# Softmax attention: VectorE instead of ScalarE reads the query-and-key pieces of the odd places

### What does this kernel compute?

```python
x = x + _L0_attn_b_ref(_layernorm(x), ...)

def _L0_attn_b_ref(resid_stream, attn_mask, W_q, W_k, W_v, W_o, b_q, b_k, b_v, b_o, ln_w, ln_b):
    # 16 heads of 64, model width 128, 256 positions, 32 items
    x = layernorm(resid_stream) * ln_w + ln_b
    q = einsum('bsd,hde->bshe', x, W_q) + b_q
    k = einsum('bsd,hde->bshe', x, W_k) + b_k
    v = einsum('bsd,hde->bshe', x, W_v) + b_v
    scores = einsum('bqhe,bkhe->bhqk', q, k) * 64 ** -0.5
    pattern = softmax(where(causal, scores, -inf))
    z = einsum('bhqk,bkhe->bqhe', pattern, v)
    return einsum('bqhe,hed->bqd', z, W_o) + b_o
```

### What does the change do?

VectorE instead of ScalarE reads the pieces `q0`, `q2`, `q4`, `q5`, `q6` and `q7` out of `ps_j`, with two `tensor_scalar` instructions each and the same waits, after the maxima (and the value piece, if there is one) of the same slot in its program. `q1` and `q3`, at even places, stay with ScalarE. The arithmetic is the same.

```diff
--- before.py
+++ after.py
@@ -569,6 +569,7 @@
     PIECES = [use for use in J_USES if use and use[0] in "qv"]
     N_PIECES = len(PIECES)
     piece = {use: n for n, use in enumerate(PIECES)}
+    BY_VECTOR = [use for use in J_USES[1::2] if use and use[0] == "q"]
     with ExitStack() as ctx:
         sb = lambda name, shape, dt=F32: ctx.enter_context(nc.sbuf_tensor("soft_" + name, shape, dt))
         bank = lambda name, n=1: ctx.enter_context(nc.psum_tensor("soft_" + name, [P, 512 * n], F32))
@@ -634,7 +635,15 @@
 
         @block.vector
         def _(dve):
-            def read_v(s, u, use):
+            def read_j(s, u, use):
+                if use in BY_VECTOR:
+                    g = int(use[1])
+                    dve.wait_ge(piece_done, count(s, N_PIECES, piece[use] + 1))
+                    if begun(s - 2):
+                        dve.wait_ge(s_done, count(s - 2, PAIRS, g + 1))
+                    dve.tensor_scalar(qT[u][:, g, :], ps_j[:, 0:S], -E ** -0.5, weight["soft_bq"][:, g:g + 1], ALU.mult, ALU.add)
+                    dve.tensor_scalar(kT[u][:, g, :], ps_j[:, S:2 * S], weight["soft_bk"][:, g:g + 1], None, ALU.add).then_inc(piece_ready, 1)
+                    return
                 if use is None or use[0] != "v":
                     return
                 j, half = divmod(int(use[1]), 2)
@@ -686,9 +695,9 @@
                                 dve.tensor_tensor_reduce(probs[w][:, i, cols], src[:, i, cols], const["neg_mask"][:, cols], 1.0, NOTHING, ALU.add, ALU.min,
                                                          neg_max[w][:, i, j:j + 1]).then_inc(max_ready, 1)
                     if live(0):
-                        read_v(s, u, J_USES[2 * g])
+                        read_j(s, u, J_USES[2 * g])
                     if live(0):
-                        read_v(s, u, J_USES[2 * g + 1])
+                        read_j(s, u, J_USES[2 * g + 1])
                     if g == 4 and live(-1):
                         ln_stats(dve, tiles(residual, s + 1), stats, mv, ln_done, s + 1)
                     if g == 6 and live(-1):
@@ -704,7 +713,7 @@
                         act.wait_ge(piece_done, count(s - 1, N_PIECES))
                     act.activation(xT[:, :], ps_j[:, 0:S], ACT.Identity, bias=weight["soft_ln_b"][:, 0:1],
                                    scale=weight["soft_ln_w"][:, 0:1]).then_inc(xt_ready, 1)
-                elif use is not None and use[0] == "q":
+                elif use is not None and use[0] == "q" and use not in BY_VECTOR:
                     g = int(use[1])
                     act.wait_ge(piece_done, count(s, N_PIECES, piece[use] + 1))
                     if begun(s - 2):
```

### What does the profiler show before the change?

The page is one execution under the profiler, slowest core; times in us unless marked ns, Lnnn a source line. Parts: engine busy times, 40 slices in busy tenths (PEclk is TensorE's granted clock), DMA queues, the critical chain, the costliest instruction groups (busy, mean ns, idle before and its releaser), DMA issues. The chain is left out here.

```text
span 4352.8 us, 156200 instructions
## 1 busy us (share of the span) xinstructions
PE 3647.0 (84%) x55151; PEld 2629.1 (60%) x55151; DVE 3195.5 (73%) x11829; ACT 2312.2 (53%) x6822; POOL 1662.3 (38%) x2412
## 2 busy tenths in 40 slices
PE   5759999999999956889898899988888876777776
PEld 4636666666666644666666666666666654444544
DVE  5855555555555574999999999999999995555556
ACT  1336666666666634666666666666666641233331
POOL 1216666666666731122222222222222223333333
PEclk9979999999999997999999999999999986889986
DMA  4000000000000003212222212222212211000001
GB/s 102 0 0 1 1 0 0 0 0 0 0 0 0 1 28 59 41 36 44 46 43 42 46 34 45 45 43 42 46 36 42 45 39 51 2 0 0 0 0 39
DMA packets 347775, 108.94 MB, mean 25 GB/s; under 512 B 291256, under 2 KB 335824, under 8 KB 347216
## 3 DMA queue, kind: packets, MB, share of 16 engines
q1 hardware_dynamic: 339232, 97.35, 10.9%
q10 hardware_dynamic: 7984, 4.00, 0.4%
HBM read 54.09 MB, written 47.19 MB: 23 GB/s over the span
## 5 line engine op out<-in xcount | busy, mean ns | idle before, releaser
L628 POOL TENSOR_SCALAR soft_probs<-soft_probs,soft_inv 128x128 f32<-128x128 f32 (+1 forms) x1024 | 763.3, 763 | 408.5 <-DVE soft_inv L670 408.5
L1286 ACT COPY delta_featT<-delta_ps_f 128x512 f32<-128x512 f32 x1024 | 580.5, 617 | 401.0 <-PE delta_ps_f L1401 400.4
L726 ACT ACTIVATE soft_probs<-soft_probs,soft_neg_max 128x128 f32<-128x128 f32 (+1 forms) x1024 | 452.3, 444 | 358.6 <-DVE soft_neg_max L686 358.6
L664 DVE COPY soft_probsT<-soft_ps_t 128x768 f32<-128x768 f32 x256 | 245.1, 958 | 496.3 <-PE soft_ps_t L804 496.3
L1401 PE MATMUL delta_ps_f<-const_ident,delta_feat_k 128*128 128x128 f32 x2048 | 426.1, 290 | 113.7 <-issue 64.2
L1125 DVE SCALAR_TENSOR_TENSOR delta_feat_q<-delta_y_q 128x256 f32<-128x256 f32 x1024 | 493.0, 481 | 26.9 <-ACT delta_y_k L1312 24.2
L1132 DVE TENSOR_TENSOR delta_feat_k<-delta_y_k 128x256 f32<-128x256 f32 x1024 | 426.5, 417 | 0.0
L1401 PE MATMUL delta_ps_f<-const_ident,delta_feat_q 128*128 128x128 f32 x2048 | 396.4, 275 | 4.8 <-issue 4.8
L1386 PE MATMUL delta_ps_j<-w_delta_qkvb,delta_hT 128*128 128x512 f32 x768 | 388.4, 614 | 0.5 <-ACT delta_hT L1303 0.5
L1224 DVE TENSOR_TENSOR delta_products<-delta_solved,delta_coeff 128x31 f32<-128x31 f32 (+15 forms) x992 | 379.6, 383 | 5.4
L1222 DVE TENSOR_TENSOR delta_solved<-delta_solved,delta_products 128x31 f32<-128x31 f32 (+15 forms) x992 | 363.4, 366 | 21.6 <-issue 13.1
(11 more groups left out here) (261 smaller groups left out, 8189.3 us busy)
## 6 DMA issues: line engine op xcount, KB each, us to landing
delta_lanes<-scratch_gram SPq DMA_DIRECT2D x64, 272.0 KB, 3.8
scratch_solved<-delta_solved SPq DMA_DIRECT2D x64, 256.0 KB, 3.2
delta_inverse<-scratch_solved SPq DMA_DIRECT2D x256, 64.0 KB, 2.3
scratch_gram<-delta_gram SPq DMA_DIRECT2D x128, 68.0 KB
scratch_gram<-delta_gram SPq DMA_DIRECT2D x256, 34.0 KB, 2.1
scratch_before<-residual SPq DMA_DIRECT2D x32, 128.0 KB, 1.8
residual<-scratch_before SPq DMA_DIRECT2D x8, 512.0 KB, 10.6
scratch_after<-residual SPq DMA_DIRECT2D x256, 16.0 KB, 1.5
```

Source lines behind the costliest of these rows:

```text
L628: pool.tensor_scalar(probs[w][:, i, cols], probs[w][:, i, cols], inv[w][:, i, j:j + 1], None, ALU.mult).then_inc(probs_ready, 1)
L726: mm = act.activation(probs[w][:, i, cols], probs[w][:, i, cols], ACT.Exp, scale=-1.0, bias=neg_max[w][:, i, j:j + 1], accum_out=sums[w][: ...
L1286: act.copy(featT[i][:, :, :].rearrange("p n (c s) -> p c n s", c=2)[:, :, :, 0:L], ps_f[i][:, :].rearrange("p (c n s) -> p c n s", c=2, s= ...
```

### How fast was the old version?

| what | value |
|---|---|
| time before, median of 3 runs (lowest, highest) | 4355.89 us (4354.19, 4356.24) |
| the profiled execution: its own time, its span | 4354.6 us, 4352.8 us |
| busy over the whole span | PE 84%, PEld 60%, DVE 73%, ACT 53%, POOL 38% |
| busy in 700 to 1300 us, inside the softmax stage | PE 570.36 us of 600, PEld 386.71, DVE 341.59, ACT 371.35, POOL 401.38 |
| granted TensorE clock in that stretch | 1.00 of full speed |
| from one item's first job to the next one's (999.97 to 1037.90 us) | 37.93 us |

### Did it help?

About level: a run takes 0.19% less time than it did.

| | before | after |
|---|---|---|
| time, median of 16 runs (lowest) | 4355.51 us (4351.56) | 4345.68 us (4343.16) |
| ratio after / before | | 0.9981, 95% interval 0.9974 to 0.9989 |
| span of the profiled execution | 4352.8 us | 4342.4 us |
| busy of 600 us, 700 to 1300: PE, DVE, ACT, POOL | 570.36, 341.59, 371.35, 401.38 us | 574.96, 410.33, 299.86, 403.19 us |
| first and last start of a scores matmul (the softmax stage) | 315.8, 1518.7 us | 316.3, 1513.1 us |

The kernel became 0.19% faster (0.11% to 0.26%), about 8 to 10 us. One run of the kernel before took 6899.37 us, far from the other fifteen (4351.56 to 4357.27), and does not count in the ratio. In the two profiled executions the softmax stage is 6.1 us shorter.

What follows compares the result with a forecast made beforehand. TensorE was taken to bound the softmax stage, its matmuls busy 570 of 600 us. A gain of 27 us less a loss of 21 made about 6 us faster: 4350 us, range 4334 to 4366.

Steps and rivals of the forecast that it cites:

- The gain: Softmax stage: TensorE's two waits an item for query-and-key pieces at even places vanish, 27 us less over 32 items.
- The price of the pair: On VectorE: two 256-column reads take some 0.75 us, so the copy of turned probabilities starts some 0.45 us later.
- the danger that was named: VectorE's pair takes 1.1 us, not 0.75; each value slot loses another 0.35 us, time near 4372 us; chance of slower 0.18.
- The value slots: TensorE waits for VectorE's later value reads: about 0.2 us lost in one slot, 0.45 in another, 21 us in all.
- The step that failed: Behind VectorE's later maxima, exponentials and scaling are delayed but have over 1 us to spare, so no loss was charged.

### Why was the prediction right in its sum, and where it missed?

The forecast was 4350 us, 6 us faster, in a range of 4334 to 4366; the measurement was 4345.68 us, 8 to 10 us faster. The direction and the range held, and so did the mechanism in the main; that the sum came so near was in part luck. The gain was 5 us too small, one loss 11 us too large, and a cost of 16 us was not charged at all; these nearly cancelled. About 4 us of the measured gain moreover arise in the delta stage, which the change does not touch. (A slot is the work for one pair of heads; an item has eight. A piece is a block of queries and keys, or of values, for TensorE's next use of the bank `ps_j`, which waits until the piece was read out.)

**The main cause.** The kernel became faster because TensorE no longer waits, in the second and third slot of an item, for a read that ScalarE could only begin behind its exponentials: these slots shrank from 5.01 and 4.84 us to 4.43 and 4.43, 0.99 us an item, 32 us over 32 items. Most of that is given back, because the same reads make VectorE late in the slots where TensorE depends on VectorE: 0.36 us in the seventh slot, 0.37 in the eighth and 0.14 in the next item's first, 0.87 us an item, 28 us (the stage as a whole came out 6.1 us shorter). With the two useful pieces (`q0` and `q2`) alone moved to VectorE, and the code placed so that no instructions were loaded in the loop, the kernel took 4321.63 us against 4353.82 (ratio 0.9922); with the four others alone, placed in the same way, 4398.0 us (1.0102). So gain and loss are not one small effect but two large ones. They do not simply add: by the slots the four alone cost 1.20 us an item, more than the change gives back. With `q0` left on ScalarE its read is late too, behind the late exponentials, and the second slot grows from 5.01 to 5.39 us; the change avoids that.

**The gain (right, somewhat small).** It was forecast that the waits ahead of the query-and-key pieces at even places vanish, worth 27 us. They did; the slots gave 32 us. The idle of the matmuls, 13.5 us in 600 before and none after, priced it 5 us short.

**The price of the pair (about right).** It was forecast that two VectorE instructions of 256 columns take 0.75 us together and put the copy off by 0.45 us. Each took 0.48 us, the pair 0.88 from the start of the first to the end of the second, and the copy came 0.47 us later. The estimate came from another VectorE instruction of 256 columns, without column scalars (0.39 us), and was 0.13 us too low; the danger that was named, a pair of 1.1 us, did not come.

**The value slots (half right).** It was forecast that the fourth slot loses 0.2 us beside its former wait and the seventh 0.45 us, 0.65 us an item. Measured: the fourth gained 0.04 us (4.83 to 4.79 us; in one item a wait of 0.24 us for VectorE's value read replaced one of 0.30 us for ScalarE's key read) and the seventh lost 0.36 us. So the term was 0.33 us an item, 11 us, too large. Part of that was rounding: in the kernel before, the fourth slot's value read ended at 1015.94 us, 0.32 us ahead of the weight load at 1016.26, which leaves 0.13 us of a delay of 0.45, not 0.2. And the delay did not arrive whole: of the copy's 0.47 us, 0.22 us was left at that slot's value read.

**The step that failed.** It was said that only reads of value pieces suffer, as the exponentials and the scaling that come later behind VectorE have over 1 us to spare; so nothing was charged to the eighth slot and the next first. They cost 0.37 and 0.14 us, 16 us in all. In the eighth slot the program puts the next item's normalisation (two instructions, 0.6 us) between the read of the last query-and-key piece and the copy. Before, that pair ran in idle time, because VectorE had no piece to wait for ahead of it; after, VectorE waits 1.23 us in order for the piece and does the normalisation only then, and the copy starts 1.08 us after the scores instead of 0.10. TensorE's next turning waits for the copy. GpSimd's scaling begins 0.97 us later (2.29 us after the eighth slot's start instead of 1.32, means of 12 items), and the next first slot's turning waits for it: the spare was less than the delay. With the normalisation put ahead of the read the two slots were 3.52 and 3.96 us and the kernel took 4335.11 us (ratio 0.9957), 10 us under the change. The seventh slot's own loss stayed (4.79 us). The forecast had looked at what the read delays by its own length and not at what its wait holds up.

**What it was not.** ScalarE's relief does not pay by itself: with four pieces taken off ScalarE and the two useful ones left on it the kernel was slower by 1.0%. Nor is a reload of instructions in the loop part of the outcome: between 700 and 1300 us there is no packet of instructions before or after the change (17 in each at the stage's start and end), though with two, four or five pieces moved instead of six, and the code not shifted, 37 to 40 appeared and VectorE stood still at every second item. With two pieces the stage took 25.5 us longer with this stall than without.

**Left open.** The value slot's own loss was seen to vanish (seventh slot 4.43 us with one piece given back to ScalarE), but that kernel stalled at its loop's turn, so its worth in time was not measured clean. Of the code's place in the stream one step alone, 45 instructions, was tried, on two kernels; which places bring the stall is open. So is what makes the delta stage differ by up to 10 us between kernels that share its code.

### What carries over to other kernels?

Price a moved instruction by slots, not by engine totals: VectorE had 43% idle, and yet the moved reads cost TensorE time in slots where VectorE's next result was waited for (0.36 and 0.37 us in the seventh and eighth). In an in-order program ask of a new read two things, how long it takes and what stands behind it while it waits; work that used to run in the gap belongs ahead of it. Move only the pieces whose readers are waited for: two of the six brought 32 us (4353.82 to 4321.63) at a good place in the stream, all six brought 8 to 10.

### What did the runs show that was not expected?

A loop can stall at its turn because of where its code lies. With only `q0` and `q2` moved, VectorE stood still for 2.25 us at one turn, its branch back (the profile calls it "issue"), and 39 packets of instructions, 0.32 MB in 600 us, were loaded; 45 instructions put at the very start of VectorE's program took away packets and stall, with the same arithmetic and schedule. The time fell from 4359.87 to 4321.63 us, 25.5 us of it in the softmax stage by the profiled executions. The Trainium skill, "Runtime: NRT & Kernel Launch", section "Instruction fetch mechanics", says that a taken branch to a target outside the window of instructions at hand forces a fetch before execution goes on; the traces agree in so far as the loop stalled only in the runs with packets, at the turn; that the loop's start lay outside such a window is not shown. That a loop of more instructions, the change's own, was spared is shown by the runs as well. So before two versions that differ in instruction count are compared, look at the packets of the instruction queue in the loop's stretch: here they told the stalled kernels (37 to 40) from the others (0).
